# Layer normalisation of the next batch's tokens cut into one-tile parts, between the heads of an attention layer

## What was changed

In the batches' loop, statistics are made of one tile in step 5 and of the other in step 6, their moments in step 7, the normalisation of a tile each in steps 8 and 9, the transposes in step 10, scale and offset of a half each in steps 11 and 12, and high and low parts in step 13. For the MLP's tokens the table AHEAD starts batch 0 in step 111 instead of 114 and batch 1 in step 118 instead of 119; the high and low parts of batch 1 stay in step 127. No operation is added or left out.

```diff
--- before.py
+++ after.py
@@ -634,8 +634,8 @@
 
 
 
-AHEAD = {114: [(0, "stats")], 115: [(0, "norm")], 116: [(0, "turn"), (0, "scale")], 118: [(0, "parts")],
-         119: [(1, "stats")], 120: [(1, "norm")], 121: [(1, "turn"), (1, "scale")], 127: [(1, "parts")]}
+AHEAD = {111: [(0, "stats")], 112: [(0, "norm")], 113: [(0, "turn")], 114: [(0, "scale")], 116: [(0, "parts")],
+         118: [(1, "stats")], 120: [(1, "norm")], 121: [(1, "turn")], 122: [(1, "scale")], 127: [(1, "parts")]}
 
 
 def dec(i):
@@ -820,7 +820,7 @@
             warm((11, 12, 8)[t], s.OTB)
         if 2 <= t < NI + 2:
             turn_p(t - 2)
-        if t % 16 == 9 and t // 16 < 7:
+        if t % 16 == 10 and t // 16 < 7:
             turn_x(t // 16 + 1)
         for b, x in AHEAD.get(t, ()):
             if x == "turn":
@@ -902,7 +902,7 @@
             probs(t - 2)
         if t in (NI + 2, NI + 3):
             mlp_gelu(c, nxt, t - NI - 2)
-        if t % 16 == 11 and t // 16 < 7:
+        if t % 16 == 13 and t // 16 < 7:
             tokens_high(t // 16 + 1)
         for b, x in AHEAD.get(t, ()):
             if x == "parts":
@@ -924,9 +924,37 @@
             w.wait_ge(S["dve_x"], n - 3)
         ln_stats(dve, w, S, "ln", n, batch_x(n), s.scr)
 
+    def half_stats(n, t):
+        w.wait_ge(S[f"ld_x{n}"] if n < 4 else S["dve_x"], 16 if n < 4 else n - 3)
+        z = dve.bn_stats(s.scr["st"][:, t, :], batch_x(n)[:, t, :])
+        if t == 1:
+            z.then_inc(S["ln_stats"])
+
+    def moments(n):
+        w.wait_ge(S["ln_stats"], n + 1)
+        dve.bn_aggr(s.scr["mv"][:, 0, :], s.scr["st"][:, 0, :])
+        dve.bn_aggr(s.scr["mv"][:, 1, :], s.scr["st"][:, 1, :]).then_inc(S["ln_moments"])
+
+    def half_norm(n, t):
+        w.wait_ge(S["dve_hlo"], n)
+        w.wait_ge(S["ln_rsqrt"], n + 1)
+        z = dve.tensor_scalar(xn[:, t, :], batch_x(n)[:, t, :], s.scr["mv"][:, t, 0:1], s.scr["rs"][:, 4 + t:5 + t],
+                              ALU.subtract, ALU.mult)
+        if t == 1:
+            z.then_inc(S["ln_xn"])
+
     def norm(n):
         w.wait_ge(S["dve_hlo"], n)
         ln_norm(dve, w, S, "ln", n, batch_x(n), s.scr)
+
+    def half_scaled(n, d):
+        a = n // 4
+        w.wait_ge(S["pe_hT"], n + 1)
+        w.wait_ge(S["ld_cols"], 16)
+        z = dve.tensor_scalar(xn[:, d, :], s.MISC[:, d * 256:d * 256 + 256], c.col("ln_s", a, d), c.col("ln_o", a, d),
+                              ALU.mult, ALU.add)
+        if d == 1:
+            z.then_inc(S["dve_hf"])
 
     def scaled(n):
         a = n // 4
@@ -1050,13 +1078,15 @@
             probs(t - 2)
         if t // 16 < 7:
             n = t // 16 + 1
+            if t % 16 in (5, 6):
+                half_stats(n, t % 16 - 5)
             if t % 16 == 7:
-                stats(n)
-            if t % 16 == 8:
-                norm(n)
-            if t % 16 == 10:
-                scaled(n)
-            if t % 16 == 11:
+                moments(n)
+            if t % 16 in (8, 9):
+                half_norm(n, t % 16 - 8)
+            if t % 16 in (11, 12):
+                half_scaled(n, t % 16 - 11)
+            if t % 16 == 13:
                 tokens_low(n)
         if t == 62:
             key_biases(1)
```

## What the kernel has to compute

```python
def _layer_norm(x, scale, offset):
    mu = jnp.mean(x, axis=-1, keepdims=True)
    var = jnp.var(x, axis=-1, keepdims=True)
    return (x - mu) * jax.lax.rsqrt(var + LN_EPS) * scale + offset

def _cross_attention(q_in, kv_in, wq, bq, wk, bk, wv, bv, wo, bo, bias_k, bias_v):
    qh = (q_in @ wq + bq).reshape(b, q_len, H, K)      # H 16, K 128, D 256, 256 tokens
    kh = (kv_in @ wk + bk).reshape(b, t, H, K)
    vh = (kv_in @ wv + bv).reshape(b, t, H, K)
    kh = jnp.concatenate([kh, bias_k], axis=1)
    vh = jnp.concatenate([vh, bias_v], axis=1)
    weights = jax.nn.softmax(jnp.einsum('bqhk,bthk->bhqt', qh, kh) / scale, axis=-1)
    ctx = jnp.einsum('bhqt,bthk->bqhk', weights, vh).reshape(b, q_len, H * K)
    return ctx @ wo + bo

res = x                                                # x is (4, 256, 256)
h = _layer_norm(x, ln1_scale, ln1_offset)
x = res + _cross_attention(h, xf_1, ...)               # attention 0
res = x
h = _layer_norm(x, ln2_scale, ln2_offset)
x = res + _cross_attention(h, xf_2, ...)               # attention 1
h = _layer_norm(x, ln_mlp_scale, ln_mlp_offset)
x = x + gelu(h @ w_fc1 + b_fc1) @ w_fc2 + b_fc2
```

## Baseline

| | |
|---|---|
| time, median of 3 runs | 1245.15 us (1241.97 to 1248.43) |
| the profiled execution: its time, its span | 1242.29 us, 1240.8 us |
| busy over the span: TensorE, VectorE, ScalarE, GpSimd | 97%, 72%, 63%, 48% |
| busy in 30 us from 50 to 80 us: TensorE, VectorE | 28.71, 27.28 us |
| from 140 to 170 us | 30.00, 23.01 us |
| from 560 to 590 us | 29.48, 24.81 us |
| from 620 to 650 us | 26.46, 19.34 us |
| granted TensorE clock in each of these stretches | 1.00 |

### Profiler output for the unedited kernel

The page is one execution under the profiler, slowest core; times in us unless marked ns, Lnnn a source line. Parts: engine busy times, 40 slices in busy tenths (PEclk is TensorE's granted clock), DMA queues, the critical chain, the costliest instruction groups (busy, mean ns, idle before and its releaser), DMA issues.

```text
span 1240.8 us, 27130 instructions
## 1 busy us (share of the span) xinstructions
PE 1198.8 (97%) x9933; PEld 1027.3 (83%) x9933; DVE 888.7 (72%) x2304; ACT 779.0 (63%) x1889; POOL 598.1 (48%) x966
## 2 busy tenths in 40 slices
PE   9999999999999999999989899999999899999997
PEld 8999999999999999999978565786675587666664
DVE  6887868778887787778864788536788564667764
ACT  5876666668866666566774566746776643555553
POOL 4874645558865454555852443504444131324333
PEclk9999999999999999999999999999999999999999
DMA  6541001104430001001320220122322012221100
GB/s 193 157 123 32 27 26 33 34 27 123 142 94 27 26 28 34 27 27 35 123 70 27 81 81 29 52 73 71 88 64 70 20 54 61 59 65 44 39 11 19
DMA packets 56820, 75.03 MB, mean 60 GB/s; under 512 B 11312, under 2 KB 30576, under 8 KB 56688
## 3 DMA queue, kind: packets, MB, share of 16 engines
q1 hardware_dynamic: 51568, 72.75, 19.5%
q0 software_dynamic: 5120, 0.56, 0.3%
HBM read 49.46 MB, written 1.05 MB: 41 GB/s over the span
## 4 chain that ended last, share of the span: by engine, by line
PE 81%; DVE 7%; issue 5%; ACT 4%; POOL 2%; DMA 1%; ACTq 0%; DVEq 0%; POOLq 0%
PE bank L125 19%; PE bank L127 18%; PE bank L126 18%; PE bank L2053 5%; PE bank L771 4%; PE bank L2000 3%; PE bank L2010 3%; PE bank L1986 2%; PE bank L2011 2%; ACT PT L2127 2%; PE bank L1982 2%; PE bank L178 1%; DMA Q<-rows 1%; PE bank L713 1%; PE bank L1737 1%
## 5 line engine op out<-in xcount | busy, mean ns | idle before, releaser
L1095 POOL TENSOR_SCALAR E<-E,rl 128x256 f32<-128x256 f32 x256 | 243.8, 963 | 213.6 <-DVE rl L980 213.4
L2127 ACT ACTIVATE PT<-bank 128x512 f32<-128x512 f32 x320 | 173.4, 594 | 92.2 <-PE bank L2011 56.0
L846 ACT ACTIVATE QTh<-bank,bqs 128x256 fp32r<-128x256 f32 x128 | 60.7, 474 | 151.4 <-PE bank L127 151.3
L2208 DVE CUSTOM_DVE_ANT_0 Em<-bank,M 128x256 bf16<-128x256 f32 x256 | 95.1, 420 | 53.7 <-PE bank L1986 22.3
L856 ACT ACTIVATE E<-bank,nm 128x257 f32<-128x257 f32 x256 | 119.4, 480 | 1.2 <-DVE nm L950 1.1
L984 DVE TENSOR_TENSOR PTl<-bank,PTh 128x512 fp32r<-128x512 f32 x128 | 88.0, 688 | 27.6 <-ACT PTh L868 27.1
L957 DVE SCALAR_TENSOR_TENSOR QTl<-bank,bqs,QTh 128x256 fp32r<-128x256 f32 x128 | 61.6, 481 | 63.0 <-ACT KT L847 62.2
L868 ACT CAST PTh<-bank 128x512 fp32r<-128x512 f32 x128 | 75.2, 587 | 43.7 <-PE bank L771 43.6
L2202 DVE TENSOR_REDUCE nm<-bank 128x1 f32<-128x512 f32 x128 | 83.4, 686 | 22.1 <-PE bank L1982 21.4
L950 DVE TENSOR_REDUCE nm<-bank 128x1 f32<-128x257 f32 x256 | 95.4, 415 | 0.0
L2000 PE MATMUL bank<-Q,K 51*128 51x256 f32 (+1 forms) x640 | 85.5, 315 | 4.4 <-DMA Q<-rows 1.9
(11 more groups left out here) (438 smaller groups left out, 4374.5 us busy)
## 6 DMA issues: line engine op xcount, KB each, us to landing
stage<-in_wts SPq DMA_DIRECT2D x99, 256.0 KB, 3.3
U<-in_vrows SPq DMA_DIRECT2D x64, 256.0 KB, 2.7
K<-stage SPq DMA_DIRECT2D x48, 128.0 KB
Q<-stage SPq DMA_DIRECT2D x48, 128.0 KB
K<-stage SPq DMA_DIRECT2D x48, 64.0 KB
Q<-stage SPq DMA_DIRECT2D x48, 64.0 KB
K<-xh SPq DMA_DIRECT2D x16, 128.0 KB, 3.0
Q<-rows POOLq DMA_DIRECT2D x96, 4.0 KB, 1.8
```

Of the source, the lines that this page charges most:

```text
L1095: m = pool.tensor_scalar(s.E[:, i % 3, t, 0:256], s.E[:, i % 3, t, 0:256], s.rl[:, r, t:t + 1], None, ALU.mult)
L2127: act.activation(s.PT[i % s.NPT][:, 2 * u:2 * u + 2, :].rearrange("p a b -> p (a b)"), s.STB[y][:], ACT.Exp).then_inc(S["t_ex"])
L2208: dve.tensor_tensor_reduce(out=s.Em[:, (2 * i + e) % 4], in0=bank[:, e * 256:e * 256 + 256], in1=s.M3[:, j, e, :], scale=-1.0, scalar=3.4e ...
```

## Forecast, written ahead of the run

TensorE was taken to bound the kernel where the change acts. The terms -0.5 - 0.7 + 0.2 + 0.2 + 0.1 = -0.7 us led from 1245.15 to 1244.4 us, range 1240.5 to 1247.8 us.

## On the chip

Change in run time: -0.25%.

The changed kernel takes 1240.95 us (median), against 1244.4 us for the kernel before measured beside it: ratio of all runs 0.9975, 95% interval 0.9965 to 0.9985, that is 3.1 us less (1.9 to 4.4; the two medians alone lie 3.45 us apart). The forecast of 0.7 us less had the direction; the size was short by a factor of about four.

A forecast was written before the change was run, and what follows sets the result against it.

The forecast's parts named there:

- TensorE is busy throughout in later batches, so parts there give nothing: Batches after the first: TensorE is always busy there, so the parts moved there gain 0 us.
- three waits for Vl: TensorE's listed waits in steps 7, 11 and 115, 1.8 us in all; the first and third go.
- The cap on the gain: First layer's heads: no matmul is taken away, so the gain can't pass TensorE's listed waits, about 5 us with OTl.
- The statistics' own term: First 16 heads, statistics in step 7: their wait for Vl goes, 0.7 us less.
- half the statistics before Vl of step 6: First 16 heads: half the statistics, now in step 5, adds 0.1 us.
- half a normalisation before that of step 10: First 16 heads: half a normalisation in step 9 now stands before a Vl and adds 0.2 us.
- the half scaling left in step 11: First 16 heads: half a scaling in step 11 now stands before a Vl and adds 0.2 us.
- the wait that the low part was to keep: First 16 heads: the low part moves from step 11 to 13, beside a weight piece; about 0.6 us of wait stays.
- Half the delay that they add: Price rule for steps 9 and 11: 0.2 us each, as 0.83 us of statistics made 0.7 us of wait.
- the normalisation that met the residual: Step 115: normalisation moves to step 112, so the wait where it met the residual goes, 0.5 us less.
- The drain after the last heads: After 620 us: the change doesn't touch it, so the OTl waits stay at 3.5 us.
- The strongest way to slower: Low part in step 13 too late for step 15's queries: about 1 us in each of seven batches, giving 1252 us.

## Looking back

### Why the prediction had the direction and missed the size

**The main cause.** The 128 heads take a step each, 16 steps to a batch, numbered from 0; an undisturbed step lasts 4.72 us. In even steps VectorE makes Vl, the low part of the values, and TensorE can write the next values only when Vl is done, because Vl is made from the one bank that they go to. The change makes the kernel 3.1 us faster (ratio 0.9975, 0.9965 to 0.9985) because VectorE's whole statistics, and in the last heads one normalisation, no longer stand before Vl. With the whole statistics moved from step 7 to step 6 of 16, and nothing cut or otherwise moved, the kernel took 1240.15 us against 1243.38 us, ratio 0.9978 (0.9967 to 0.9989), and step 8 of each of batches 1 to 6 went from 5.00 us or more to 4.72 or 4.73 us. With the new table AHEAD alone the last 15 steps got the same 1.24 us shorter as in the changed kernel. The traces of the changed kernel show 2.38 us over the heads: 1.57 us in batches 1 to 6, 1.24 us in the last head steps, less 0.43 us lost in batch 0. The cutting into parts isn't what helps: in steps 0 to 111 the one move of the statistics gave 2.96 us, and the changed kernel gave 1.14 us.

**The step that failed: "TensorE is busy throughout in later batches, so parts there give nothing".** It took the matmuls' busy time (30.00 of 30 us, from 140 to 170 us) and their list of waits (three waits for Vl, 1.8 us) for the whole loss. That stretch holds none of the steps that lose time; the nearest, step 8 of batch 1, ends at 133.92 us. Nor would the matmuls' row have shown it: matmuls start every 0.12 us and are drawn 0.28 us long, so a stall of up to 0.16 us leaves no gap in that row. The weight loads showed six waits for Vl that the matmuls' list lacks. In step 8 of batch 1 of the kernel before the two rows differ, over 5.00 us that should be 4.72 (the columns: start and end, length, matmuls, weight loads, VectorE, ScalarE, GpSimd, clock, DMA share, GB/s):

```profile
128.92:133.92 5.00, 4.98 (x43) 4.78 (x42) 4.97 (x15) 3.19 (x9) 3.19 (x6) 1.00 0.16 52
```

Matmuls are busy for 4.98 us and weight loads for 4.78. With the statistics in step 6 the same step has both busy for 4.72 of 4.72 us. Such a loss stands in step 8 of each of batches 1 to 6 (0.28 us in four of them, 0.34 us in batch 4, 0.50 us in batch 3): 1.96 us gained there, of which the tokens' low part, now in step 13, takes 0.33 us back in step 14 of batch 3. The Trainium skill, "Perfetto Trace Analysis", section "Identifying the Most-Contended Engine", says that the busy share of matmuls is no good measure of how close TensorE is to its limit, because matmuls are pipelined, and has the busy share of the weight loads read in its place. The trace agrees (4.78 against 4.98 us). Its section "Tensor Engine Instruction (MATMUL, LD_WEIGHTS)" adds that the end of a matmul is estimated by the profiler and not observed. The trace agrees: in that step matmuls are drawn 0.28 us long whether the next starts 0.12 or 0.31 us after them.

**The cap on the gain.** That the gain can't pass the waits listed for Vl (1.8 us) fell with the same reading, for 2.38 us went in the heads. Waits were missing from the list, and a wait costs more than its idle time: the three that were listed cost 2.55 us by the length of their steps, and in step 8 of batch 1 the restart added 0.10 us to 0.19 us. The rule that a stretch with TensorE busy all the time can only be made shorter by fewer matmuls doesn't hold where that busy time is read from the matmuls' row.

**Batch 0.** The forecast had 0.2 us gained, and 0.43 us were lost. The statistics' own term held (0.7 us forecast, 0.77 us measured in step 8). The parts newly put into odd steps were taken too small: half the statistics before Vl of step 6 cost 0.33 us (0.1 forecast), half a normalisation before that of step 10 0.42 us (0.2), and the low part, moved from step 11 to 13, with the half scaling left in step 11, cost 0.45 us more than before (0.2); of this the wait that the low part was to keep came out right (0.6 us forecast, 0.58 us measured). "Half the delay that they add" was wrong where a weight piece had already used the slack: there half a statistics (0.34 us of VectorE) cost 0.33 us and half a normalisation (0.41 us) 0.42 us. These prices are read from the lengths of the steps; no run moved one of these parts alone.

**The last heads.** 0.5 us was forecast for the normalisation that met the residual, and 1.24 us came. Step 116 lost 1.22 us, 0.44 us of it transposes that moved and 0.78 us stall; with only that normalisation moved one step later, the heads got 0.8 us shorter too. Another 0.49 us came from step 120, as the statistics of the MLP's second tokens went from odd step 119 to even step 118, and 0.28 us were given back in step 112, since those of the first went to odd step 111. Neither had a term in the sum. The 0.2 us left over are spread over steps 117 and 121 to 123, each 0.04 to 0.09 us shorter. The drain after the last heads stayed as forecast (waits for OTl 3.5 and 3.6 us).

**The strongest way to slower** (the low part in step 13 too late for the next batch's first queries in step 15) didn't occur: steps 15 took 4.70 to 4.74 us, against 4.70 or 4.71 us before.

**Luck in the number.** 1240.95 us lies 0.45 us inside the range of 1240.5 to 1247.8 us. That range was made from the spread of the runs before, not from doubt about the terms of the sum. That the result fell into it is partly luck, and says little for the sum.

**Left open.** Between 2.38 us in the heads and 3.1 us in the measured times lie 0.7 us, less than the interval is wide. Most of it need not be real: 23 later runs of the kernel before had a median of 1243.38 us, 1.0 us less than the 1244.4 us measured beside the changed kernel. An estimate by a straight line of time against granted clock, through these 23 runs and all runs of the changed kernel and its variants, puts the changed kernel 2.7 us (2.2 to 3.3) below them at equal clock, the table AHEAD alone 1.3 us and the moved statistics alone 3.0 us; the heads' steps gave 2.4, 1.3 and 3.0 us.

### What to carry to other kernels

When two engines run in step, write down for each piece of side work which hand-over it stands before, and count a bank that is given back as a hand-over too. Moving side work behind that hand-over can be worth more than making it smaller, and needs no new code. (Whether a second bank for the values would take this wait away as well, no run shows.) Small stalls on TensorE are read from the pitch of repeated work first, and from the weight loads, whose list missed some too; not from the matmuls' busy share, which was over 99% in a step that lost 6%. A delay is free up to the slack, the time by which the hand-over was early (0.79 us in batch 1, next to none beside a weight piece in batch 0); what goes beyond it is paid in full, with a restart on top, so an estimate has to ask first what has already used the slack in that stretch.

### What the runs showed of the hardware

- A stall costs more than the time waited: the first matmul after it is followed by the next after 0.19 to 0.23 us instead of 0.12 (the stalls for Vl in the traces before and after), and its weight load starts 0.00 to 0.04 us ahead of it instead of 0.11.
- TensorE's mean granted clock over 30 us was 1.00 in one execution and 0.94 in another in the same stretch of untouched work, with the same busy time; such a mean lies between the two levels, 2.4 and 1.2 GHz. Two such drops made about 2 us, nearly what the change gives in the heads, so one profiled span can't judge a change of this size.
